# C rows replicated in fp32 by one-hot blocks of TensorE, and 16 instead of 12 steps' products on GpSimd, in a selective-scan kernel

**Profile.** The page is one execution under the profiler, slowest core; times in us unless marked ns, Lnnn a source line. Parts: engine busy times, 40 slices in busy tenths (PEclk is TensorE's granted clock), DMA queues, the critical chain, the costliest instruction groups (busy, mean ns, idle before and its releaser), DMA issues. The chain is left out here.

```text
span 565.8 us, 7955 instructions; the slowest of 8 cores (552.7 to 565.8 us)
## 1 busy us (share of the span) xinstructions
PE 460.8 (81%) x2898; PEld 219.2 (39%) x2898; DVE 424.5 (75%) x423; ACT 294.6 (52%) x557; POOL 345.9 (61%) x228
## 2 busy tenths in 40 slices
PE   6994787778778577998777567978889999998996
PEld 4331111111111111453111103415767787886884
DVE  2758999999999888789999999895244346543542
ACT  2667845774564854545776344441135428652463
POOL 3177899599968899997959999882410051000400
PEclk9997799999979975589987977889899999997889
DMA  8438937566759835857745799841260000000000
GB/s 211 111 86 211 216 112 196 131 168 150 194 135 230 203 95 149 182 151 185 184 111 152 182 232 236 203 105 57 56 210 25 0 2 3 1 1 1 2 2 15
DMA packets 24327, 69.26 MB, mean 122 GB/s; under 512 B 6432, under 2 KB 8416, under 8 KB 24032
## 3 DMA queue, kind: packets, MB, share of 16 engines
q1 hardware_dynamic: 23392, 67.18, 48.1%
q0 software_dynamic: 896, 1.57, 1.2%
HBM read 66.05 MB, written 1.90 MB: 120 GB/s over the span
## 5 line engine op out<-in xcount | busy, mean ns | idle before, releaser
L956 POOL TENSOR_TENSOR m_dBx<-m_dtx,m_brep 128x1024 f32<-128x1024 f32 x94 | 219.1, 2355 | 26.1 <-DVE m_hst L1096 19.6
L744 ACT ACTIVATE m_dA<-m_dt,m_aneg 128x512 f32<-128x512 f32 x180 | 119.0, 684 | 122.8 <-DVE m_hst L1100 92.0
L1100 DVE TENSOR_TENSOR_SCAN m_hst<-m_dA,m_dBx 128x1024 f32<-128x1024 f32 x60 | 136.8, 2280 | 5.5 <-ACT m_dA L744 2.8
L521 PE MATMUL m_acc<-m_hst,ident 64*64 64x512 f32 x768 | 123.2, 717 | 14.3 <-POOL m_hst L943 6.3
L502 PE MATMUL m_crep<-m_cpart,m_pick 128*128 128x512 bf16 x168 | 59.3, 440 | 61.0 <-DVE m_hst L1076 56.2
L1076 DVE TENSOR_TENSOR m_hst<-m_hst,m_crep 128x1024 f32<-128x1024 f32 x84 | 100.6, 1198 | 8.8 <-PE m_crep L502 8.7
L1658 POOL COPY t_xw<-t_xnp 97x100 f32<-97x100 f32 (+2 forms) x66 | 15.9, 298 | 101.3 <-DVE t_xnp L1784 101.3
L502 PEld LDWEIGHTS m_crep<-m_cpart,m_pick 128*128 128x128 bf16 x168 | 10.2, 101 | 133.3 <-DVE m_hst L1076 106.1
L521 PEld LDWEIGHTS m_acc<-m_hst,ident 64*64 64x64 f32 x768 | 22.1, 148 | 68.8 <-issue 40.2
L1107 DVE TENSOR_TENSOR_SCAN m_hst<-m_dA,m_hst,m_dBx 128x512 f32<-128x512 f32 x30 | 38.5, 1283 | 1.7 <-ACT m_dA L744 0.8
L1103 DVE TENSOR_TENSOR_SCAN m_hst<-m_dA,m_dBx 128x512 f32<-128x512 f32 x30 | 36.5, 1216 | 1.2 <-POOL m_dBx L956 1.2
(11 more groups left out here) (275 smaller groups left out, 722.8 us busy)
## 6 DMA issues: line engine op xcount, KB each, us to landing
m_brep<-bc SPq DMA_DIRECT2D x192, 256.0 KB, 4.8
m_dAx<-bc SPq DMA_DIRECT2D x24, 256.0 KB, 5.4
t_table<-in_table SPq DMA_DIRECT2D x1, 1526.0 KB, 10.4
m_cw<-in_convw SPq DMA_DIRECT2D x2, 672.0 KB, 7.0
t_table<-in_table SPq DMA_DIRECT2D x1, 1045.5 KB, 12.5
m_brep<-in_x SPq DMA_DIRECT2D x2, 384.0 KB, 3.8
m_cres<-m_bcs SPq DMA_DIRECT2D x6, 128.0 KB, 3.7
feat<-m_fe SPq DMA_DIRECT2D x4, 192.0 KB, 2.8
```

Source lines behind the costliest of these rows:

```text
L521: mm = pe.matmul(half(acc, b)[LO * h:LO * h + LO], ident[rows, rows], half(hst[rows, g % H_RING, :], h), start=s == 0, stop=s == NS - 1)
L744: nc.scalar.activation(dA_half(q), half(dt[:, i % DT_RING, :], h), ACT.Exp, scale=aneg[:, t, j, s:s + 1]).then_inc(dA_done, 1)
L956: pool.tensor_tensor(dBx[:, g % B_RING, :], dtx[:, i % DTX_RING, :], brep[:, g % R_RING, :], ALU.mult).then_inc(dBx_done, 1)
L1100: dve.tensor_tensor_scan(out, dA[:, a:a + L], inp, 0.0, ALU.mult, ALU.add).then_inc(scan_done, 1)
```

**Timings so far.**

| what | before |
|---|---|
| median of 3 runs | 563.73 us |
| the profiled execution, time | 567.6 us |
| its span on the slowest core (others 552.7 and up) | 565.8 us |
| TensorE busy | 460.8 us |
| VectorE busy | 424.5 us |
| GpSimd busy | 345.9 us |
| ScalarE busy | 294.6 us |
| first scan to the end of the last | 47.8 to about 385 us |
| VectorE busy from 80 to 382 us | 287.35 of 302 us |
| GpSimd busy from 200 to 240 us | 39.15 of 40 us |

**Computes.**

```python
dbl = einsum('bld,od->blo', xh, xpw)                      # 12 dt rows, 16 B rows, 16 C rows
dt  = softplus(einsum('blr,dr->bld', dbl[..., :12], dtw) + dtb)
Bm, Cm = dbl[..., 12:28], dbl[..., 28:]
def step(s, (xt, dtt, bt, ct)):
    s = s * exp(dtt[:, :, None] * A) + (dtt * xt)[:, :, None] * bt[:, None, :]
    return s, einsum('bds,bs->bd', s, ct)                 # the product with the C row
y = (ys + xh * dsk) * silu(z)
```

**Modification.** The rows of `bcs` now hold B once and C twice (partitions 32 to 63 and 96 to 127), so that a step's C row is replicated by four fp32 one-hot matmuls of 32 rows by 64 columns. The split, its casts, its subtractions and its DMAs go. The first B row is replicated by TensorE too. GpSimd takes the products of four more steps (34, 43, 72, 75), and its C rows have buffers of their own. Four z projections and two token turns move from before the first step into the steps; the convolution of the second turn goes two taps a step.

```diff
-SPLUS = {1: -1, 2: 15, 3: 37, 4: 47, 5: 65}
-Z_AT = {57 + u: 2 * TILES + u for u in range(2 * TILES)}
+SPLUS = {1: -1, 2: 16, 3: 37, 4: 47, 5: 65}
+Z_AT = {**{n: n + 3 for n in range(3)}, **{57 + u: 2 * TILES + u for u in range(2 * TILES)}}
-GATHER_AT = {1: 2, 2: 3}
-CONV_AT = {at + tap: (n, tap) for n, at in enumerate([3, 7, 11, 17, 21, 25]) for tap in range(TAPS)}
+GATHER_AT = {3 + u: u for u in range(4)}
+CONV_AT = {at + k: (n, (2 * k, 2 * k + 1)) for n, at in enumerate([8, 10, 12, 14, 18, 20]) for k in range(TAPS // 2)}
...
-POOL_C = [26, 37, 40, 58, 61, 78, 81, 84, 87, 90, 93, 94]
-STORE_AT, CHI_AT, CAST64_AT, CAST96_AT, SUB_AT = 44, 40, 42, 46, {42: 0, 45: 1}
+POOL_C = [26, 34, 37, 40, 43, 58, 61, 72, 75, 78, 81, 84, 87, 90, 93, 94]
+STORE_AT = 44
...
+            def one_hot(base, s, i, h, t, dst):
+                rows = slice(base, base + BC)
+                return pe.matmul(dst[LO * i:LO * i + LO], pickf[rows, s, i:i + 1].broadcast_to([BC, LO]), half(bcs[rows, t, :], h),
+                                 start=True, stop=True)
+            for h in range(2):
+                for i in range(2):
+                    mm = one_hot(0, 0, i, h, 0, half(first_b, h))
+            mm.then_inc(first_b_mm, 1)
...
             def replicate(g):
                 _, s, t, _ = place(g)
-                if s == 0:
-                    pe.wait_ge(ccast_done, 2 * (t + 1))
-                    pe.wait_ge(pick_done, 1)
-                    pe.wait_ge(gat_done, 2)
+                if g == 0:
+                    pe.wait_ge(z_done, 2)
+                elif s == 0:
+                    pe.wait_ge(bcs_done, 2 * t + 2)
                 if g in POOL_C:
                     return
                 if g:
                     pe.wait_ge(hC_done, dve_products(g))
-                for h in range(2):
-                    mm = pe.matmul(half(crep, h), pick[:, s, :, :].rearrange("p i m -> p (i m)"), half(cpart[:, t, :], h),
-                                   start=True, stop=True)
+                for i in range(2):
+                    for h in range(2):
+                        mm = one_hot(C_ROWS[h], s, i, h, t, half(crep, h))
                 mm.then_inc(crep_mm, 1)
...
             store_bc(0)
-            load_b(0)
-            sp.wait_ge(brep_in[0], 32)
             load_b(1)
             load_b(2)
...
-                if g in SUB_AT:
-                    q = SUB_AT[g]
...
-                    pool.tensor_tensor(cres[:, :], cres[:, :], cpart[:, 1, :], ALU.subtract).then_inc(csub_done, 1)
...
-            dve.wait_ge(chi_done, 1)
-            dve.tensor_tensor(cres[:, :], cres[:, :], cpart[:, 0, :], ALU.subtract).then_inc(csub_done, 1)
             dve.wait_ge(half_dtx, 1)
             dve.wait_ge(dtx_done, 1)
-            dve.wait_ge(brep_in[0], 32)
-            dve.tensor_tensor(dBx[:, 0, :], dtx[:, 0, :], brep[:, 0, :], ALU.mult).then_inc(first_dBx, 1)
+            dve.wait_ge(first_b_mm, 1)
+            dve.tensor_tensor(dBx[:, 0, :], dtx[:, 0, :], first_b, ALU.mult).then_inc(first_dBx, 1)
...
                 if g == 0:
-                    dve.wait_ge(ccast_done, 1)
-                    dve.tensor_tensor(cres[2 * BC:P, :], cres[2 * BC:P, :], cpart[2 * BC:P, 0, :], ALU.subtract).then_inc(csub_done, 1)
                     dve.wait_ge(brep_in[1], 32)
                     dve.tensor_tensor(dBx[:, 1, :], dtx[:, 0, :], brep[:, 1, :], ALU.mult).then_inc(dBx_done, 1)
```

More of the change, by code:

```diff
@@ L38 @@
 PRMS = PRM_W + TAPS
-XPW = 2 * BC + 2 * RANK + 1
+DT_ROW, ONE_ROW = 2 * BC, 2 * BC + 2 * RANK
+DT_END = ONE_ROW + 1
+C_ROWS = [BC, 3 * BC]
+XPW = P
 CB = C + 1
@@ L131, in mamba @@
         cdev = sb("m_cdev", [C, 2, C])
-        one = sb("m_one", [XR, 1])
+        one = sb("m_one", [XPW, 1])
         minus = sb("m_minus", [P, 1])
@@ L148, in mamba @@
         pickf = sb("m_pickf", [P, NS, 2])
-        pick = sb("m_pick", [P, NS, 2, LO], BF16)
         dtw = sb("m_dtw", [XR, TURNS, TILES, P])
@@ L158, in mamba @@
         dtx = sb("m_dtx", [P, DTX_RING, L])
-        bcs = sb("m_bcs", [XPW, L])
-        cres = sb("m_cres", [P, L])
-        cpart = sb("m_cpart", [P, TURNS, L], BF16)
+        bcs = sb("m_bcs", [XPW, TURNS, L])
+        crow = sb("m_crow", [P, 2, L])
         tmp = sb("m_tmp", [P, 2, L])
@@ L181, in mamba @@
         acc = ps("m_acc", [P, L])
-        dA = ps("m_dA", [P, DA_RING * HALF])
+        dA = ps("m_dA", [P, (DA_RING + 1) * HALF])
         crep = ps("m_crep", [P, L])
-        work = ps("m_work", [P, HALF])
+        work = dA[:, DA_RING * HALF:(DA_RING + 1) * HALF]
+        first_b = dA[:, L:2 * L]
         start = [acc, dA[:, 0:L], crep]
@@ L201, in mamba @@
         pad_set = sem("m_pad_set")
-        pick_done = sem("m_pick_done")
+        first_b_mm = sem("m_first_b_mm")
         stats = sem("m_stats")
@@ L237, in mamba @@
         csb_in = [sem(f"m_csb_in{n}") for n in range(2)]
[L238 to L241, removed]
         dt_mm = sem("m_dt_mm")
@@ L295, in dA_half, with b_loads @@
             return dA[:, (q % DA_RING) * HALF:(q % DA_RING + 1) * HALF]
+        def b_loads(g):
+            return 32 * (g // R_RING + (1 if g % R_RING else 0))
         def dve_products(g):
             return g - len([c for c in POOL_C if c < g])
-        z_banks = [dA_half(0), dA_half(1), spare[0], half(crep, 0), half(crep, 1), work[:, :]]
         def z_bank(u):
-            return z_banks[u] if u < 2 * TILES else work[:, :]
+            return half(crep, u) if u < 2 else work[:, :]
         @block.sync
@@ L331, in store_bc @@
                 sp.wait_ge(bcs_done, 2 * t + 2)
[L332 to L338, removed]
+                sp.dma_start(d["bc"][t, 0:BC], bcs[0:BC, t, :]).then_inc(bc_out[t], 16)
                 sp.wait_ge(bc_out[t], 16)
             def store_c(t):
-                sp.dma_start(d["bc"][t, BC:2 * BC], bcs[BC:2 * BC, :]).then_inc(c_out[t], 16)
+                sp.dma_start(d["bc"][t, BC:2 * BC], bcs[BC:2 * BC, t, :]).then_inc(c_out[t], 16)
             def load_c(c):
@@ L347, in load_c @@
                 _, s, t, _ = place(c)
-                used = [a for a in AHEAD if a < c]
-                if used:
-                    sp.wait_ge(scan_done, used[-1] + 1)
                 if k >= 2:
@@ L354, in load_c @@
                 for q in range(2):
-                    sp.dma_start(dAx[LO * q:LO * q + LO, k % 2, :],
+                    sp.dma_start(crow[LO * q:LO * q + LO, k % 2, :],
                                  d["bc"][t, BC + q * NS + s].partition_broadcast(LO)).then_inc(csb_in[k % 2], 16)
@@ L364, in _ @@
             store_bc(0)
-            load_b(0)
-            sp.wait_ge(brep_in[0], 32)
             load_b(1)
             load_b(2)
-            store_c(0)
             sp.wait_ge(xn_done, 2)
             load_b(3)
-            for g in range(R_RING, STEPS):
+            load_b(R_RING)
+            store_c(0)
+            for g in range(R_RING + 1, STEPS):
                 if g == STORE_AT:
@@ L375, in _ @@
                     store_c(1)
-                sp.wait_ge(first_dBx if g == R_RING else dBx_done, max(g - R_RING, 1))
+                sp.wait_ge(dBx_done, g - R_RING)
                 load_b(g)
@@ L469, in _, with time_step @@
                         mm.then_inc(bc_mm, 1)
+            def time_step(t, j, h, dst):
+                pe.matmul(dst, dtw[DT_ROW:DT_END, t, j, :], half(bcs[DT_ROW:DT_END, t, :], h), start=True, stop=True).then_inc(dt_mm, 1)
             for h in range(2):
                 pe.wait_ge(bcs_done, h + 1)
-                pe.matmul(half(acc, h), dtw[2 * BC:XPW, 0, 0, :], half(bcs, h)[2 * BC:XPW], start=True, stop=True).then_inc(dt_mm, 1)
+                time_step(0, 0, h, half(acc, h))
+            def one_hot(base, s, i, h, t, dst):
[6 more added lines that the diff above has]
+            mm.then_inc(first_b_mm, 1)
             def project_z(u):
@@ L476, in project_z @@
                 j, i = divmod(v, 2)
[L477 to L480, removed]
+                if u == 2:
+                    pe.wait_ge(first_dBx, 1)
                 elif u == 2 * TILES:
                     pe.wait_ge(fe_done, KT // 2)
-                elif u > 2 * TILES:
+                elif u > 2:
                     pe.wait_ge(z_done, u)
@@ L559, in beside @@
                     elif i == 2:
-                        pe.wait_ge(cv_done, 3)
+                        pe.wait_ge(cv_done, 4)
                     elif i == 3:
@@ L566, in beside @@
                         pe.wait_ge(z_done, 4 * TILES)
-                    pe.matmul(work[:, :], dtw[2 * BC:XPW, t, j, :], half(bcs, h)[2 * BC:XPW], start=True, stop=True).then_inc(dt_mm, 1)
+                    time_step(t, j, h, work[:, :])
                 if g in GATHER_AT:
                     u = GATHER_AT[g]
-                    if u == 2:
-                        pe.wait_ge(z_done, 5)
+                    if u == 0:
+                        pe.wait_ge(z_done, 2 * TILES)
                     else:
@@ L575, in beside @@
                 if g in CONV_AT:
```

(48 more changed lines are left out.)

**Forecast.** VectorE was taken to bound the 96 steps, with GpSimd close behind and TensorE unchanged. Gains of 4.5 us at the start and 3.4 and 1.4 us in the steps sum to 9.3 us, giving 554.4 us, range 545 to 566.

**Effect.** The kernel now needs 7.6% more time.

The changed kernel takes 620.12 us (median of 4 runs, 607.67 to 640.68) against 565.37 us for the kernel before on the same chip (563.64 to 567.97). The ratio is 1.0758, 95% interval 1.0667 to 1.085: 7.6% slower, where 554.4 us had been forecast. The medians in this document hold runs in which one die of the chip was slowed, and the ratios leave those runs out, so a ratio can be lower than the medians suggest. The profiled execution took 607.67 us, its span is 605.9 us.

What follows compares the result with a forecast made beforehand.

Steps and rivals of the forecast that it cites:

- TensorE: no change.: C-row replication in the steps: four fp32 blocks take about 1.0 us, as the bf16 pair with 1.03, if 32-row blocks overlap.
- Through the 96 steps VectorE sets the pace.: All steps: VectorE, busy 39.90 of 40 us from 280 to 320 us, is the bound, GpSimd close behind at 32.79.
- Start: 4.5 us gained.: Before the third scan: without subtractions and the wait for casts it starts at 53.8 us, not 58.72; 4.5 us counted.
- Four products leave VectorE, 3.4 and 1.4 us gained.: Products moved to GpSimd: 3.4 us gained around steps 34 to 43, 1.4 us around steps 72 to 75.
- the 9.3 us of the sum: Whole kernel: total forecast gain, 4.5 us at the start plus 3.4 and 1.4 us in the steps.
- The slower side: Replication in the steps: one-hot blocks run one after another, up to 4 us at low clock; near 583 us. Slower: 0.09.

**Why the prediction was wrong.**

The forecast was 554.4 us; the kernel became 7.6% slower (ratio 1.0758, interval 1.0667 to 1.085). The main cause lies in TensorE, in two parts of about equal size. The replication of the C rows now runs in blocks of 32 of its 128 rows, and the granted clock in the 96 steps fell from 0.86 to 0.92 on the cores to 0.76 to 0.82; in the kernel before, the cut in rows alone cost 4.1%. And the fp32 blocks take twice the time of the bf16 pair, in steps where TensorE had become the bound. Most of it was lost from the scan of step 48 to that of step 60, where the output projection also runs: a median of 58.0 us against 41.4, and 74.1 on the slowest core.

**"TensorE: no change."** This is the step that failed, in two ways.

- The count. The forecast read a row of eight records and 1.99 us as eight blocks in two groups, so four blocks at 1.0 us, equal to the bf16 pair at 1.03. But an fp32 matmul leaves two records in the trace (768 for the 384 matmuls of the total). The 1.99 us were four blocks, overlapped already, and the four one-hot blocks took 1.98 us at the low clock. At the full one they took 1.02 from start to start (101.65 and 102.67 us), the bf16 pair 0.53 (99.92 and 100.45). In total the replication rose from 0.71 to 1.40 us a step. The Trainium skill, "FP8 and Floating Point Precision", section "TensorE Precision Notes", says that true fp32 takes four passes through the array. The trace before agrees: fp32 matmuls of 512 columns over all rows start 0.86 us apart at the full clock (32.21 and 33.07 us), which is 4 times 512 columns at 2.4 GHz.
- The clock. The forecast carried the clock of before over to the new kernel. With only the rows of the replication cut from 128 to 32 in the kernel before, its matmul counts and columns untouched, it took 590.62 us, 4.1% more (3.8% to 4.4%), and its clock over the steps fell to 0.67 to 0.73. Seven of its eight cores took 60.8 us from the scan of step 48 to that of step 60, at clock 0.50. With the changed kernel's C rows rounded to bf16 it was 3.6% slower than before with 32-row blocks, and 0.35% faster (0.8% faster to 0.1% slower) with 128-row blocks.

**"Through the 96 steps VectorE sets the pace."** This was read from one stretch, 280 to 320 us, and it failed where it mattered. On the slowest core of the kernel before, TensorE was busy for 45.39 of 46.00 us from 220 to 266 us, and VectorE for 40.61. So TensorE had next to no room in these steps for a longer replication or a lower clock.

**How the 7.6% divides.** These are the ratios to the kernel before. With C rounded to bf16 the changed kernel went from 0.9965 with 128-row blocks to 1.0363 with 32-row blocks, a factor of 1.040 for the rows; from there to 1.0758 with fp32 in the 32-row blocks, a factor of 1.038. The split is that of this order: fp32 blocks over 128 rows were not run. The second factor is not the price of TensorE time as such: with every bf16 pair issued twice the kernel before took 0.9974 of its time (0.9929 to 1.0018), as TensorE had the room and its clock rose to 0.93 to 0.97. It is the price of that time where TensorE is the bound already, as these rows suggest. Between 240 and 290 us the changed kernel's TensorE was busy for 50.00 of 50 us at clock 0.50, and a step took 6.63 us.

At the full clock it is the denser schedule that leaves no room for fp32. Here is the stretch from the scan of step 12 to that of step 24, in which the convolution runs, in the kernel before (core 0), in the changed one (core 0), and in the changed one with C in bf16 over 128 rows (core 3):

```profile
92.90:134.90 42.00, 32.60 (x172) 6.74 (x172) 41.64 (x30) 28.50 (x39) 33.94 (x16) 1.00 0.66 166
```

```profile
92.30:139.30 47.00, 45.84 (x284) 10.48 (x280) 42.42 (x29) 29.67 (x41) 34.12 (x16) 1.00 0.70 159
```

```profile
90.70:132.30 41.60, 37.99 (x230) 10.04 (x228) 41.49 (x29) 29.48 (x41) 32.03 (x15) 1.00 0.68 166
```

All three stand at clock 1.00. Two taps of the convolution a step cost nothing by themselves (41.6 us against 42.0), and with the fp32 blocks beside them the stretch takes 47.0. So fp32 costs 5.4 us in these steps even without a low clock. What it costs at a high clock over the whole kernel was not isolated: a filler matmul over the full array, put ahead of every replication, brought the clock back to 0.88 to 0.93 but took so much of TensorE that the kernel still was 6.1% slower.

**"Start: 4.5 us gained."** The size came out about right on six of eight cores, the chain behind it less so. On the core that it was worked out on, the first scan was forecast for 46.6 us and began at 48.41, later than the 47.82 of before; the third was forecast for 53.8 and began at 55.66, a gain of 3.1 us over 58.72. Over the six cores the third scan begins at 54.9 to 57.0 us, against 57.5 to 64.1 before on all eight; the medians over all cores are 55.8 and 59.9, a gain of 4.2 us. On cores 5 and 7 it begins at 63.5 and 63.6: ScalarE stood idle for 6.69 and 8.22 us ahead of its second z copy, and the profile names only a release from outside the core's engines. What that was stays open; core 1 of the kernel before has 3.86 us of the same. Core 5 was the slowest of the profiled run.

**"Four products leave VectorE, 3.4 and 1.4 us gained."** This did not show. In the changed kernel VectorE waited 51.2 us for `crep`, so its own time no longer counted, and with 12 products on GpSimd instead of 16 the kernel took 612.21 us beside 620.12, in ranges that overlap; its lowest run was 601.87 beside 607.67, so the four products may have cost time instead. With C rounded to bf16, its blocks over 128 rows and the clock mostly back, the rest of the change was worth 0.35% (interval from 0.8% faster to 0.1% slower), not the 9.3 us of the sum. There the third scan to the last took a median of 322 us, against 319 before, so the start's gain was given back inside the steps. VectorE waited 8.8 to 14.4 us for `crep` there (0 to 8.7 before), GpSimd was busy 272.5 to 276.2 of 300 us between 80 and 380 us (267.0 to 272.5 before), and the clock at 0.84 to 0.91 was a little under that of before. Which of these takes it back was not separated.

**The slower side.** It was priced at 583 us, with blocks that run one after another. They did overlap (1.98 us for the four at the low clock, not 4), so this way was not the one taken. The time came from a fall of the clock and from blocks twice as long as counted, and neither was among its risks.

**What to carry to other kernels.**

A matmul that uses fewer rows of the array can have consequences for its neighbours: compare the granted clock of the stretch, not only the matmul's own duration. Before work is added to an engine that seems to have room, look for the stretch in which it is fullest: TensorE was busy for 231.51 of 300 us over the steps before, and for 45.39 of 46.00 where the time was lost. Before a duration is carried over from a row, count how many records one matmul leaves (768 records for 384 matmuls in fp32 here). Where TensorE has room, wide bf16 work that looks wasteful can cost nothing: doubled here, it changed the time by a factor of 0.9974.

**What the runs showed of the hardware.**

- A TensorE that is busy all the time can stay at the low one of its two levels, 1.2 GHz. In the changed kernel it was busy for 50.00 of 50 us at clock 0.50, with 32-row and 64-row blocks and the output projection. With C in bf16 and the replication over 128 rows, the same stretch ran at 0.97. Wide rows are no guarantee: the kernel before was also busy for 20.00 of 20 us at clock 0.50 from 220 to 240 us, on its slowest core, and came back to 1.00 by 245 us. The Trainium skill, "TensorE: Matmul & The Clock Gate", section "What's actually happening", says that a monitor sets the clock's ratio by how busy TensorE has been recently. Taken as the busy time of a profile, the traces here don't agree with it: three kernels show 50.00 of 50 us busy at 0.50.
- The clock came back even where the further rows meet only zero weights. With the changed kernel's C in bf16 and blocks over 128 rows, 96 of them with zero weights, it was 0.84 to 0.91 over the steps, against 0.65 to 0.70 with blocks of 32 rows.
- The clock can pay for added work: with the bf16 replication issued twice, TensorE's busy time on its other large group, the total over the states, fell from 123.2 to 113.5 us, as the clock over the steps rose from 0.86 to 0.93 on that core.
- Blocks of fp32 in different row groups and column groups did overlap fourfold. Four blocks of 32x64 took 1.02 us at the full clock, where one fp32 matmul over all rows takes 0.86. Four blocks of one row group, two by two in columns, took 2.08 us as the first B row was replicated, at a clock of 0.92.
